# The recurrence's layer norm moved from token rows to feature columns, with square root, spreading and last product each one step later

## The chip, the cores and the metric

The kernel runs on one core of a Trainium2 chip. Its metric is the device time of one execution in microseconds (us), the median of several runs. Engines are named as in the profile: PE is TensorE (PEld its weight loads), DVE is VectorE, ACT is ScalarE, POOL is GpSimd, SP is SyncE.

## The reference, cut to what matters

```python
x = x + recurrence(layernorm(x))        # x: 16 x 128 x 128 (sequence, token, feature)
x = x + ffn(layernorm(x))               # attention of 16 heads, then one of 4 experts a token

def stack(x):                           # run forwards, and backwards on the flipped sequence
    h = x
    for i in range(4):                  # layers
        z, t = sigmoid(h @ Wz[i].T + bz[i]), tanh(h @ Wh[i].T + bh[i])
        s = linear_scan(1 - z, z * t)   # s[k] = a[k] * s[k-1] + b[k] along the tokens
        h = layer_norm(s + h if i else s) * gamma + beta   # mean and variance over 128 features
    return h
# recurrence = concat(forward, backward) @ fusion_W.T + fusion_b; both directions use the same weights
```

## The kernel before, in words

The 16 sequences are cut into four chunks of 512 tokens. A step k of a layer is one chunk in one direction (8 steps a layer, 32 in all); data lies with features on the 128 partitions and 512 tokens as columns. In layer 0 both directions share one gate product.

A step's work, in four instruction streams ordered by hand and tied by semaphores: TensorE multiplies the input by the gate weights (`gate_in`, L696/L701, 512 columns of f32); ScalarE takes sigmoid and tanh (`gates`, L1046, L1048); GpSimd clips the decay (`decay`, L463); VectorE makes the inflow (`inflow`, L1278) and scans (`scan`, L1290). The norm then works with tokens on partitions: TensorE turns the four tiles of 128 tokens of the scan and of its residual into rows (`to_rows`, L714, L718), VectorE takes statistics of each (`stats`, L1296), GpSimd makes coefficients for two steps at once with seven small operations and a power of -1/2 (`layer_norm`, L478 to L494, the power L488), ScalarE or VectorE normalises the rows (`norm`, L1056, L1308), TensorE turns them back (`to_cols`, L675) and ScalarE applies gamma and beta on the way out (`affine`, L1063). Two steps form a window; the norm trails the scan by one to three windows.

VectorE normalises all four chunks of the input ahead of layer 0. After the last step TensorE makes the fusion product of chunk 0 (`fusion`, L771), VectorE adds it to x, takes statistics and a 12-link chain of small operations and normalises (L360), TensorE turns the rows and makes keys and queries (L783, L787), VectorE spreads them over heads (L1514, L1521), and the first scores (L818) open attention, whose 16 sequences follow, then 19 tiles of the experts. In attention GpSimd adds the fusion bias to x (`add_bias`) and prepares later chunks.

## Time and profile before

| | us |
|---|---|
| median of 3 runs | 330.11 |
| lowest and highest of them | 327.94, 330.77 |
| span of the profiled execution | 324.6 |
| VectorE busy in it | 244.1 |
| TensorE busy in it | 247.6 |

The span runs from the first to the last instruction of the profiled execution; a run's time also holds what lies around it, here 5.5 us from span to median. Busy time of TensorE holds the modelled ends of its products, which overlap, so rates are read from the distance of starts. The granted clock is TensorE's, 1.00 for 2.4 GHz and 0.50 for 1.2 GHz.

### The profile page before, as it was taken

The numbers are of one execution on the slowest core, as the hardware profiler recorded it, in microseconds if no ns is written. First come the engines' busy times: TensorE is split into PE (matmuls) and PEld (weight loads), VectorE is DVE, ScalarE is ACT, GpSimd is POOL, SyncE is SP. The second block draws the span as 40 slices with busy tenths as digits, with TensorE's granted clock in tenths as the row PEclk, the third lists the DMA queues.
The fourth block names the chain that finished last, engine by engine and source line by source line (L and its number), as shares of the span: only waits on it lengthen the run. The fifth ranks groups of instructions, "written<-read, shape, count | busy, mean of one in ns | idle before, by whom it ended". The sixth has DMA issues, their size and how long they took to land.

```text
span 324.6 us, 7284 instructions
## 1 busy us (share of the span) xinstructions
PE 247.6 (76%) x2319; PEld 167.3 (52%) x2319; DVE 244.1 (75%) x670; ACT 187.5 (58%) x408; POOL 166.3 (51%) x349
## 2 busy tenths in 40 slices
PE   1567658686687866688799999799899978579960
PEld 1234425455455546354455556455555768479860
DVE  4996879989879797477457577859988778728881
ACT  3224598898977996545664765555556433325410
POOL 2315567656755566612384157566143254735674
PEclk9996699999988999559999999999999997979995
DMA  4799950000000000000000000010015254446600
GB/s 143 206 333 336 336 154 2 1 0 2 0 0 1 4 0 2 0 0 0 2 2 0 6 2 1 6 64 2 2 71 163 68 159 124 150 115 197 178 25 22
DMA packets 22011, 23.37 MB, mean 72 GB/s; under 512 B 1841, under 2 KB 18638, under 8 KB 21974
## 3 DMA queue, kind: packets, MB, share of 16 engines
q1 hardware_dynamic: 20598, 19.72, 21.3%
q0 software_dynamic: 1376, 3.18, 2.8%
q8 instruction: 19, 0.31, 0.4%
q14 instruction: 18, 0.15, 0.2%
HBM read 10.80 MB, written 12.29 MB: 71 GB/s over the span
## 4 chain that ended last, share of the span: by engine, by line
PE 32%; DVE 31%; POOL 15%; issue 11%; SPq 3%; DMA 3%; ACT 3%; DVEq 1%; POOLq 1%; ACTq 0%
PE scores L818 7%; POOL ln_tmp L488 6%; PE bank L867 6%; DVE pair_st L1296 5%; DVE early L1290 5%; DVE mneg L1414 3%; PE bank L675 2%; PE scores L966 2%; PE scores L834 2%; DVE early L360 2%; DVE sums L1422 1%; PE scores L701 1%; PE bank L981 1%; PE bank L771 1%; PE scores L838 1%
## 5 line engine op out<-in xcount | busy, mean ns | idle before, releaser
L1414 DVE TENSOR_REDUCE mneg<-scores 128x8 bf16<-128x1024 f32 x32 | 38.9, 1219 | 27.7 <-PE scores L818 27.7
L1150 ACT ACTIVATE probs<-scores 128x1024 f32<-128x1024 f32 x32 | 33.0, 1030 | 29.6 <-PE scores L838 29.5
L1290 DVE TENSOR_TENSOR_SCAN early<-a_both,bank 128x512 f32<-128x512 f32 x32 | 38.8, 1212 | 4.7 <-issue 4.4
L463 POOL TENSOR_SCALAR a_both<-early 128x508 f32<-128x508 f32 x32 | 19.7, 614 | 33.1 <-ACT early L1046 29.2
L675 PE MATMUL bank<-ident,early 128*128 128x128 f32 x136 | 24.7, 313 | 8.1 <-DVE early L360 3.5
L714 PE MATMUL scores<-ident,early 128*128 128x128 f32 x64 | 15.9, 313 | 17.5 <-DVE early L1308 16.5
L590 POOL DMA_INDIRECT sorted_rows<-pay,place x16 | 16.2, 1011 | 21.4 <-DVE place L1472 17.9
L488 POOL TENSOR_TENSOR ln_tmp<-ln_tmp,minus_half 128x8 f32<-128x8 f32 x16 | 26.4, 1649 | 1.3
L1046 ACT ACTIVATE early<-scores,gate_wT 128x512 f32<-128x512 f32 x28 | 20.0, 713 | 9.1 <-PE scores L696 3.5
L1056 ACT ACTIVATE early<-bank,pair_co 128x128 f32<-128x128 f32 x64 | 24.4, 487 | 0.7 <-POOLq L496 0.7
L1220 ACT ACTIVATE h_fwd<-scores,b_at 128x128 f32<-128x128 f32 x47 | 14.2, 364 | 18.2 <-PE scores L966 18.2
L966 PE MATMUL scores<-h_bwd,w_of 128*128 128x128 f32 x152 | 22.5, 295 | 2.7 <-issue 1.4
L675 PEld LDWEIGHTS bank<-ident,early 128*128 128x128 f32 x136 | 18.2, 160 | 11.9 <-DVE early L360 4.1
L714 PEld LDWEIGHTS scores<-ident,early 128*128 128x128 f32 x64 | 9.9, 163 | 27.4 <-issue 27.4
L1278 DVE SCALAR_TENSOR_TENSOR bank<-early,scores 128x512 f32<-128x512 f32 x28 | 19.2, 687 | 6.3 <-ACT scores L1048 5.6
L981 PE MATMUL bank<-w_s,h_fwd 128*128 x152 | 22.1, 293 | 2.3 <-DVE h_fwd L1582 2.3
L714 PE MATMUL bank<-ident,early 128*128 128x128 f32 x64 | 14.6, 297 | 11.0 <-ACT early L1056 11.0
L966 PEld LDWEIGHTS scores<-h_bwd,w_of 128*128 128x128 f32 x152 | 19.8, 204 | 5.0 <-issue 5.0
L981 PEld LDWEIGHTS bank<-w_s,h_fwd 128*128 128x128 f32 x152 | 20.1, 206 | 3.4 <-issue 3.4
L714 PEld LDWEIGHTS bank<-ident,early 128*128 128x128 f32 x64 | 9.4, 152 | 22.3 <-issue 21.5
L818 PE MATMUL scores<-k_even,q_cols 32*128 32x512 f32 x64 | 18.5, 702 | 3.1 <-DVE mneg L1414 1.6
L1144 ACT ACTIVATE mnegT<-bank,row 128x128 bf16<-128x128 f32 x64 | 18.3, 376 | 3.7 <-PE bank L853 3.6
(240 smaller groups left out, 694.3 us busy)
## 6 DMA issues: line engine op xcount, KB each, us to landing
sorted_rows<-blank SPq DMA_DIRECT2D x1, 8710.0 KB, 32.7
w_of<-in_L_ffn_W_dram SPq DMA_DIRECT2D x19, 256.0 KB, 3.0
late<-sorted_rows SPq DMA_DIRECT2D x15, 130.0 KB, 2.4
x_rows<-in_x_dram SPq DMA_DIRECT2D x4, 256.0 KB, 3.2
w_s<-in_L_ffn_W_dram SPq DMA_DIRECT2D x4, 256.0 KB, 4.1
x_rows<-sorted_rows SPq DMA_DIRECT2D x4, 130.0 KB, 2.4
ctx_rows<-in_ctx_dram SPq DMA_DIRECT2D x1, 256.0 KB, 3.4
ctx_rows<-in_L_ffn_b_dram SPq DMA_DIRECT2D x1, 256.0 KB, 32.5
```

The costliest lines, as they stand in the source:

```text
L463: pool.tensor_scalar(a_buf[d][:, (k // 2) % 2, :, keep], tiles(keep_buf[:, i, :])[:, :, keep], CLAMP_HI, CLAMP_LO, ALU.min, ALU.max).then_ ...
L488: pool.tensor_tensor(r, v, minus_half[:, :], ALU.pow).then_inc(s["ln_p"], 1)
L675: return pe.transpose(dst, src, ident[0:n, 0:n])
L714: last = pe.matmul(dst, s_buf[:, k % 4, t * P:(t + 1) * P], ident[:, :], is_transpose=True, start=True, stop=(n < STEPS))
L818: last = pe.matmul(scores[:, max_at(n, h) + i, :], q_cols[rows, g % 2, at], k_own[g % 2][rows, t, :, :].rearrange("p j c -> p (j c)"), sta ...
L966: last = pe.matmul(hidden_half(i, c), w1_of[:, i % W1_BUFS, cols], xs[:, i % 4, :], start=True, stop=True)
L981: last = pe.matmul(dst, hidT[:, i % 2, c * P:(c + 1) * P], w2_s[:, bass.ds(at + c * P, P)], start=False, stop=(c == FC - 1))
L1046: act.activation(keep_buf[:, i, :], src, ACT.Sigmoid, bias=w[:, P + 1:P + 2], scale=-sign).then_inc(s["keep_r"], dirs)
L1056: last = act.activation(n_buf[:, k % 4, i, :], rows_bank(k)[:, i * P:(i + 1) * P], ACT.Identity, scale=pair_co[:, slot, 0, at + i:at + i + 1],
L1150: act.activation(probs[:, n % 2, :, :].rearrange("p (i h j) q -> p h i j q", i=2, j=4)[:, h], exp_banks, ACT.Exp, scale=SCALE).then_inc(s[ ...
L1290: dve.tensor_tensor_scan(out_s, a, b, 0.0, ALU.mult, ALU.add).then_inc(s["s_ready"], 1)
L1414: dve.tensor_reduce(mneg[:, n % 2, h::2, 0:4], high_banks if max_at(n, h) else low_banks, AX.X, ALU.max, negate=True).then_inc(s["mx_r"], 1)
```

## The change

The norm stays with features on partitions. For a step n, with a matrix that subtracts the mean over features (`cen`, or `ncen` with the sign turned, or `cen_g` with gamma in it), TensorE makes the centred sum of scan and residual straight in PSUM: `residual_in` (from layer 1 on) and `center`, each a product of 512 columns. ScalarE writes its square and a copy (`square`: two activations of 512 columns). TensorE sums the squares over features by four products with a single column (`variance`), which leaves one variance for each token, tokens on partitions, 4 columns. VectorE adds epsilon while it takes them from PSUM (`spare`); GpSimd raises them to -1/2 (`root`, 128x4). TensorE spreads the roots over all partitions by turning a broadcast of each of the four columns (`spread`), and VectorE multiplies (`scale`) into the next layer's input. Gamma and beta go into the gate weights, the gate bias and the fusion weights, so the input of a layer is stored without them.

In the stream of TensorE a step m is now: `spread(m-3)`, `gate_in(m+2)`, `residual_in(m)`, `variance(m-1)`, `center(m)`. ScalarE: `square(m-1)`, sigmoid and tanh of m+2. GpSimd: `decay(m+2)`, `root(m-2)`. VectorE: `inflow(m)`, `spare(m-2)`, `scan(m)`, `scale(m-3)`. The statistics, the GpSimd chain, the turns to rows and back, `norm` and `affine` are gone. Chunks 1 to 3 of the input go through the same path as steps -3 to -1; chunk 0 is normalised by VectorE as before. The small weights and ctx are loaded from ScalarE's queue instead of SyncE's. At the joint GpSimd makes the front norm's coefficients in place of VectorE's chain; VectorE spreads only the first sequence's keys and queries over heads, GpSimd the other three. `add_bias` and the zeroing of v_z move from attention into the recurrence. The diff, cut to its core:

```diff
-FRONT_NORM, FIRST_NORM = (None, 0, 1, 3), (2, 4, 5, 6)
+FRONT_NORM, FIRST_NORM = (0, 1, 2, 4), (3, 5, 6, 7)
+AHEAD = 2
+XC = 3
+BEHIND = 3
+RING = 2
...
-        def rows_bank(k):
-            return bank[2 + k % 4]
-        cols_bank, b_bank = bank[6], bank[7]
-        def norm_done(l, k):
-            m = l * PAIRS + k // 2
-            if k % 2 == 0 and m % 2 == 0:
-                return "n_dve", m // 2 + 1
-            return "n_act", m + 1 + (m + k % 2) // 2
+        b_bank, var_bank = bank[7], bank[5]
+        NSTEP = LAYERS * STEPS
...
+        def cen_bank(n):
+            return bank[2 + n % RING]
+        def root_bank(n):
+            return bank[4 if n % 2 == 0 else 6]
...
+            def decay(n):
+                l, k = divmod(n, STEPS)
+                i = k % 4
+                wait(pool, "keep_r", n + (2 if l == 0 else 1))
+                wait(pool, "s_ready", n - (2 if l == 0 else 3))
+                for d in ((0, 1) if l == 0 else (k % 2,)):
...
-            def layer_norm(l, j):
...
+            def root(n):
+                e = n + XC
+                pool.wait_ge(s["var_r"], e + 1)
+                wait(pool, "spread_p", e - 1)
+                pool.tensor_tensor(root_rows[:, e % 2, :], var_rows[:, e % 2, :], minus_half[:, 0:TPC],
+                                   ALU.pow).then_inc(s["root_r"], 1)
...
+            root(-3)
+            decay(0)
+            for m in range(NSTEP - 1):
+                if m + AHEAD < STEPS:
+                    if m % 2 == 0:
+                        decay(m + AHEAD)
+                elif m + AHEAD < NSTEP:
+                    decay(m + AHEAD)
+                root(m - 2)
+                if m in (8, 12, 16, 20):
+                    add_bias((m - 8) // 4)
+                if m in (10, 14, 18, 22):
+                    zero_odd((m - 10) // 4)
...
+            def gate_in(n):
+                l, k = divmod(n, STEPS)
+                if l == 0:
+                    wait(pe, "b_r", n - 2)
+                    if n == 0:
+                        pe.wait_ge(s["x_cols"], 1)
+                    else:
+                        pe.wait_ge(s["scaled"], n // 2)
+                    if n == STEPS - 2:
+                        pe.wait_ge(s["prep_cols"], 5)
+                    pe.matmul(u_bank(k, True)[:, :], gate_wT[:, 0, 0:P], xT[:, chunk_of(k)],
+                              start=True, stop=True).then_inc(s["u_ready"], 2)
+                    return
+                if n == STEPS:
+                    pe.wait_ge(s["prep_cols"], 3)
+                    pe.wait_ge(s["fb_r"], 1)
+                pe.wait_ge(s["b_r"], n - 2 if n == STEPS else n - 1)
+                pe.wait_ge(s["scaled"], n - STEPS + XC + 1)
+                pe.matmul(u_bank(k, False)[:, :], gate_wg[:, l - 1, :], h[k % 2][:, chunk_of(k)],
+                          start=True, stop=True).then_inc(s["u_ready"], 1)
+            def residual_in(n):
+                wait(pe, "centred_r", n + XC - 1)
+                if n >= STEPS:
+                    pe.wait_ge(s["scaled"], n - STEPS + XC + 1)
+                    pe.matmul(cen_bank(n)[:, :], cen_g[:, :], h[n % 2][:, chunk_of(n)], start=True, stop=False)
+            def center(n):
+                if n < 0:
+                    pe.wait_ge(s["raw_r"], n + XC + 1)
+                    pe.matmul(cen_bank(n)[:, :], cen[:, :], raw_cols[:, n + XC, :], start=True, stop=True).then_inc(s["cen_p"], 1)
+                    return
+                pe.wait_ge(s["s_ready"], n + 1)
+                pe.matmul(cen_bank(n)[:, :], ncen[:, :], s_buf[:, n % 4, :], start=(n < STEPS), stop=True).then_inc(s["cen_p"], 1)
+            def variance(n):
+                e = n + XC
+                pe.wait_ge(s["sq_r"], e + 1)
+                wait(pe, "var_r", e)
+                for t in range(TPC):
+                    last = pe.matmul(var_bank[:, t:t + 1], squares[:, e % 2, t * P:(t + 1) * P], mean_col[:, :],
+                                     start=True, stop=True)
+                last.then_inc(s["var_p"], 1)
+            def spread(n):
+                e = n + XC
+                pe.wait_ge(s["root_r"], e + 1)
+                wait(pe, "scaled", e - 1)
+                dst = root_bank(n)
+                for t in range(TPC):
+                    last = turn(dst[:, t * P:(t + 1) * P], root_rows[:, e % 2, t:t + 1].to_broadcast([P, P]))
+                last.then_inc(s["spread_p"], 1)
...
+            center(-3)
+            center(-2)
+            variance(-3)
+            pe.wait_ge(s["x_norm"], 1)
+            for t in range(TPC):
+                last = turn(bank[7][:, t * P:(t + 1) * P], x0_rows[:, t, :])
+            last.then_inc(s["x_rowsT"], 1)
-            def window(l, j, first=0, last=PAIRS, layer0=False):
-                gate_in(l, 2 * j, layer0)
-                if first <= j - 1 < last:
-                    to_rows(l, 2 * j - 2)
-                if first <= j - 3 < last:
-                    to_cols(l, 2 * j - 6)
-                if not layer0:
-                    gate_in(l, 2 * j + 1)
-                if first <= j - 1 < last:
-                    to_rows(l, 2 * j - 1)
-                if first <= j - 3 < last:
-                    to_cols(l, 2 * j - 5)
-            for j in range(PAIRS):
-                window(0, j, layer0=True)
-                for c in ((1, 2), (3,), (), ())[j]:
-                    turn_x(c)
-                if j == 1:
-                    pe.wait_ge(s["fw_in"], 16)
-                    for a in range(2):
-                        last = turn(bank[6][:, a * P:(a + 1) * P], fw_rows[:, a, :])
-                    last.then_inc(s["prep_T"], 1)
-                    pe.wait_ge(s["prep_cols"], 3)
-            for l in range(1, LAYERS):
-                for j in range(PAIRS):
-                    window(l, j, first=-PAIRS)
+            gate_in(0)
+            residual_in(-1)
+            center(-1)
+            variance(-2)
+            def step(m):
+                spread(m - 3)
+                if m + AHEAD < STEPS:
+                    if m % 2 == 0:
+                        gate_in(m + AHEAD)
+                elif m + AHEAD < NSTEP:
+                    gate_in(m + AHEAD)
+                if m == NSTEP - 2:
+                    pe.wait_ge(s["b_r"], NSTEP - 1)
+                    fusion(0, bank[0])
+                residual_in(m)
+                if m == 3:
+                    prepare()
+                if m == 5:
+                    fusion_bias()
+                variance(m - 1)
+                center(m)
...
+            for m in range(NSTEP):
+                step(m)
+            spread(NSTEP - 3)
+            spread(NSTEP - 2)
+            variance(NSTEP - 1)
+            pe.wait_ge(s["centred_r"], NSTEP + XC - 1)
-            queries(0, bank[3])
+            queries(0, bank[1])
+            spread(NSTEP - 1)
...
+            def square(n):
+                e = n + XC
+                act.wait_ge(s["cen_p"], e + 1)
+                wait(act, "var_p", e - 1)
+                wait(act, "scaled", e - 2)
+                src, bias = cen_bank(n)[:, :], 0.0 if n < STEPS else cbeta[:, :]
+                act.activation(squares[:, e % 2, :], src, ACT.Square, bias=bias).then_inc(s["sq_r"], 1)
+                act.activation(centred[:, e % 3, :], src, ACT.Identity, bias=bias).then_inc(s["centred_r"], 1)
...
+            for m in range(NSTEP + 1):
+                square(m - 1)
+                n = m + AHEAD
+                gated = n < NSTEP and (n >= STEPS or n % 2 == 0)
+                if gated:
+                    keep_of(n)
+                if gated:
+                    tanh_of(n)
+                if m == NSTEP - 2:
+                    act.activation(sums[:, 0:TPC], ident[:, 0:TPC], ACT.Exp)
...
+            def spare(n):
+                e = n + XC
+                dve.wait_ge(s["var_p"], e + 1)
+                wait(dve, "root_r", e - 1)
+                dve.tensor_scalar(var_rows[:, e % 2, :], var_bank[:, 0:TPC], EPS, None, ALU.add).then_inc(s["var_r"], 1)
+            def scale(n):
+                e = n + XC
+                dve.wait_ge(s["centred_r"], e + 1)
+                dve.wait_ge(s["spread_p"], e + 1)
+                dst = xT[:, (e + 1) * CHUNK:(e + 2) * CHUNK] if n < 0 else h[n % 2][:, chunk_of(n)]
+                last = dve.tensor_tensor(dst, centred[:, e % 3, :], root_bank(n)[:, :], ALU.mult)
+                last.then_inc(s["scaled"], 1)
+            spare(-3)
+            for m in range(NSTEP - 1):
+                if m % 2 == 0 or m >= STEPS:
+                    inflow(m)
+                spare(m - 2)
+                scan(m)
+                scale(m - BEHIND)
...
+            inflow(NSTEP - 1)
+            spare(NSTEP - 3)
-            front = Norm(ch, x1_tile)
-            window(LAYERS - 1, PAIRS + 1, scans=False, before_norm=lambda: front.finish(ch, xn_tile, "xn_r"))
+            SharedNorm(FRONT_NORM[0], 0, x1_tile)
+            scan(NSTEP - 1)
+            scale(NSTEP - 1 - BEHIND)
+            spare(NSTEP - 2)
+            scale(NSTEP - 3)
+            dve.wait_ge(s["norm_co_r"], FRONT_NORM[0] + 1)
+            for i in range(TPC):
+                last = dve.tensor_scalar(xn[:, i, :], x1[:, i, :], norm_co[:, 0, 0, i:i + 1], norm_co[:, 0, 1, i:i + 1],
+                                         ALU.mult, ALU.add)
+            last.then_inc(s["xn_r"], 1)
+            scale(NSTEP - 2)
+            spare(NSTEP - 1)
...
-                last = dve.tensor_scalar(k_own[0][:, :, j, :], tiles(bank[2][:, :]), col(R_BK), own[:, j:j + 1],
+                last = dve.tensor_scalar(k_own[0][:, 0, j, :], bank[2][:, 0:P], col(R_BK), own[:, j:j + 1],
+                rest = slice(0 if g else 1, TPC)
```

## Rows read from the trace of the kernel before

**Rows 1.** The page's first part: busy time of each engine over the span.

```profile
PE 247.6 (76%) x2319; PEld 167.3 (52%) x2319; DVE 244.1 (75%) x670; ACT 187.5 (58%) x408; POOL 166.3 (51%) x349
```

**Rows 2.** Chain of waits, 54 to 81 us; shares by line, then one piece.

```profile
by line: POOL ln_tmp L488 30.5%; DVE early L1290 17.3%; DVE pair_st L1296 17.2%; issue 13.9%; POOL ln_tmp L478 3.9%; POOL ln_tmp L484 3.8%; POOL ln_tmp L486 3.8%; POOL ln_sum L479 3.2%; POOL ln_tmp L482 3.1%; POOL pair_co L493 2.9%; POOL a_
...
61.56 1.65 POOL ln_tmp L488
```

**Rows 3.** Busy time by stage: engines, granted clock (1.00 is 2.4 GHz), DMA, GB/s.

```profile
17.30:43.50 26.20, 17.73 (x59) 10.53 (x57) 21.03 (x59) 13.27 (x27) 11.62 (x28) 0.74 1.10 330
...
54.60:67.40 12.80, 9.26 (x56) 6.33 (x56) 11.69 (x28) 11.80 (x25) 8.32 (x20) 1.00 0.00 1
...
122.60:137.20 14.60, 9.32 (x51) 6.85 (x50) 8.26 (x38) 9.22 (x21) 8.52 (x39) 0.74 0.00 1
...
137.20:150.00 12.80, 11.29 (x51) 6.93 (x54) 9.64 (x14) 5.74 (x14) 3.17 (x3) 0.63 0.00 0
...
150.00:258.00 108.00, 100.15 (x1484) 58.45 (x1481) 78.56 (x161) 63.49 (x131) 50.22 (x89) 1.00 0.09 28
```

**Rows 4.** Timeline, steps of layer 2: start us, us, engine, line, operation.

```profile
63.64 1.02 PE L701 MATMUL scores<-h_bwd,gate_wT 128*128 128x512 f32 x2
...
64.50 0.27 PE L714 MATMUL scores<-ident,early 128*128 128x128 f32 x1
...
64.70 0.69 ACT L1046 ACTIVATE early<-scores,gate_wT 128x512 f32<-128x512 f32 x1
...
65.37 0.60 PE L675 MATMUL bank<-ident,early 128*128 128x128 f32 x4
...
65.47 0.61 POOL L463 TENSOR_SCALAR a_both<-early 128x508 f32<-128x508 f32 x1 [0.95 <-ACT early L1046]
...
65.81 1.02 PE L701 MATMUL scores<-h_fwd,gate_wT 128*128 128x512 f32 x2
...
70.40 0.61 POOL L463 TENSOR_SCALAR a_both<-early 128x508 f32<-128x508 f32 x1 [0.26 <-POOL pair_co L494]
...
71.09 1.22 DVE L1290 TENSOR_TENSOR_SCAN early<-a_both,bank 128x512 f32<-128x512 f32 x1 [0.42 <-issue]
```

**Rows 5.** Timeline of TensorE, products of few columns, 268 to 270 us.

```profile
268.81 0.38 PE L887 MATMUL bank<-before,ones_f 128*128 128x16 f32 x2
269.03 0.36 PE L889 MATMUL bank<-before,ones_f 128*128 128x4 f32 x2
```

**Rows 6.** GpSimd's power of 128x4, by source line: least, median, most ns.

```profile
L563 POOL TENSOR_TENSOR norm_tmp<-norm_tmp,minus_half x7: 1017/1039/1389, 154.9 to 265.0; 128x4 f32<-128x4 f32 x7
```

**Rows 7.** VectorE by line: scan, inflow (by the page), sum with a PSUM operand.

```profile
L1290 DVE TENSOR_TENSOR_SCAN early<-a_both,bank 128x512 f32<-128x512 f32 x32 | 38.8, 1212 | 4.7 <-issue 4.4
...
L1278 DVE SCALAR_TENSOR_TENSOR bank<-early,scores 128x512 f32<-128x512 f32 x28 | 19.2, 687 | 6.3 <-ACT scores L1048 5.6
...
L1394 DVE TENSOR_TENSOR x<-x_rows,bank x3: 676/676/677, 152.0 to 200.5; 128x512 f32<-128x512 f32 x3
```

**Rows 8.** Timeline, marks of start, recurrence, joint and attention.

```profile
8.50 1.12 PE L675 MATMUL scores<-ident,early 128*128 128x128 f32 x4 [2.12 <-DVE early L360]
...
10.46 2.04 PE L696 MATMUL scores<-early,gate_wT 128*128 128x512 f32 x2 [0.84 <-ACT early L1036]
...
39.32 1.83 PE L701 MATMUL scores<-h_fwd,gate_wT 128*128 128x512 f32 x2
...
117.59 1.02 PE L701 MATMUL scores<-h_bwd,gate_wT 128*128 128x512 f32 x2
...
131.88 1.11 DVE L360 TENSOR_SCALAR xn<-x,co 128x128 f32<-128x128 f32 x4
...
140.31 2.71 PE L818 MATMUL scores<-k_even,q_cols 32*128 32x512 f32 x8 [1.51 <-DVE k_even L1514]
...
149.72 0.70 PE L818 MATMUL scores<-k_even,q_cols 32*128 32x512 f32 x2
```

**Rows 9.** Timeline of ScalarE: the load of its function table.

```profile
0.80 1.28 ACT L1020 ACT_TABLE_LOAD   x1 [0.80 <-PEq L1648]
```

More of the change, by code:

```diff
@@ L677, in _, with fusion_bias @@
+            def fusion_bias():
+                pe.wait_ge(s["b_r"], 6)
+                pe.wait_ge(s["prep_cols"], 5)
+                pe.wait_ge(s["consts"], 1)
+                for a in range(2):
+                    last = pe.matmul(bank[0][:, 0:P], ones_f[:, :], fw_beta[:, a, :], start=(a == 0), stop=(a == 1))
+                last.then_inc(s["fb_p"], 1)
             pe.wait_ge(s["ident_done"], 4)
```

466 lines of the change are left out of this document (160 added, 306 removed).

## The prediction, made before the changed kernel ran

> **What bounds the kernel now.** I read four views, from coarse to fine. The busy shares first [rows 1]: TensorE 76%, VectorE 75% of the span, so no engine is full over the whole and the limits must be sought by stage. The windows by stage next [rows 3]: in a layer of the recurrence VectorE works 11.69 of 12.80 us and ScalarE 11.80, TensorE 9.26 with its modelled ends counted; in attention TensorE shows 100.15 of 108.00. Third, the chain of waits inside the recurrence [rows 2]: GpSimd's power L488 alone holds 30.5% of the chain, 1.65 us a time, with the scan and the statistics of VectorE behind it. So the recurrence is a loop through GpSimd's coefficients, the next decay, VectorE's scan and its statistics, with VectorE nearly full. Its pace: gate product 8 starts at 39.32, gate product 31 at 117.59 [rows 8], 78.27 us for 23 steps, 3.40 us a step. Last, the timeline at the marks of the joint [rows 8]: from gate product 31 to the first scores at 140.31 pass 22.7 us, and the granted clock there is 0.74, then 0.63 [rows 3].
>
> The change removes what this chain shows. The question is what the new step costs on the engine that had room, TensorE, and which waits close a new loop.
>
> **TensorE's step.** A product of 512 f32 columns keeps TensorE from 63.64 to 64.50, 0.86 us at the full clock [rows 4]; the duration in the row, 1.02, contains the end that overlaps the next. Four turns take from 65.37 to 65.81, 0.44 [rows 4]. Before, a step is one product and twelve turns: 0.86 + 3 x 0.44 = 2.18 us. After, from layer 1 on, it is three products (gate, residual, centring), 3 x 0.86 = 2.58; the spreading, four turns, 0.44; and four variance products of one column. None of these stands in the trace. The nearest rows are products of 16 and 4 columns with the same 128x128 f32 weights, 0.22 us from start to start (268.81 to 269.03) [rows 5], so there the columns are not what counts. Below, a turn's 0.11 (one weight load instead of two); above, 0.22. I take 0.22, the row nearest in kind: 0.88 in all. Sum 2.58 + 0.44 + 0.88 = 3.90 us, already above 3.40.
>
> **The loop of a step.** The orders close a ring that is nearly the same length. `spread(m-2)` opens TensorE's step m+1, ahead of `gate_in(m+3)`. It needs `root(m-2)`, which GpSimd's order puts behind `decay(m+2)`. That waits for the sigmoid of m+2, and that for `gate_in(m+2)`. Moving root and spreading one step later doesn't open the ring, because every step passes through it once. Its terms: gate product to sigmoid 63.64 to 64.70, 1.06; sigmoid to decay 64.70 to 65.47, 0.77; decay 0.61 [rows 4]; power of 128x4 1.04, the median [rows 6]; from GpSimd to the waiting engine 0.08 (70.40 + 0.61 to 71.09), spreading 0.44 [rows 4]. Sum 4.00 us. ScalarE's square and copy don't lengthen it: the centring product ends TensorE's step, so its result comes 1.06 after its start, 1.30 ahead of the next gate product at the least, and two activations of at most 0.69 each are done when that product is.
>
> So a step takes the larger of 3.90 and 4.00. I take 4.00, with 3.90 (ring shorter than its rows) and 4.3 (0.06 more at each of its five handovers, and gaps in TensorE's queue) as ends. VectorE is no bound: scan 1.21, inflow 0.69, scaling 0.68 [rows 7] and a small read of PSUM, under 0.3, make under 2.9 us. Nor is ScalarE: four activations, 2.8 at most. The work taken from VectorE (statistics, a quarter of the normalising) therefore saves nothing once TensorE and the ring are late. 23 steps x (4.00 - 3.40) = **+13.8 us** (+11.5 to +20.7).
>
> **Start and layer 0.** Three chunks no longer pass through VectorE ahead of the first scans. But chunk 0's turn now stands in TensorE's queue behind two centring products and a variance group. Before, that turn ran at 8.50 at the lower clock level (four turns, 1.12) and the first gate product at 10.46 [rows 8]. After, I let the centrings begin at 8: 2 x 0.86, 0.88, the turn 0.44 with its copy 0.7, the wait for the square some 0.2 to 1; then gate, sigmoid, two decays, scan, and `scale(-3)`, for which gate product 2 waits: 1.06 + 0.77 + 1.22 + 1.3 + 0.7. That puts gate product 2 near 17.2 at the full clock, 3.6 later if the products before it run at half; I take 19. A pair of layer-0 steps then has its own ring: 1.06 + 0.77 + 1.22 (both directions' decays) + 1.04 + 0.08 + 0.44 + variance 0.88 + centring 0.86 + next spreading 0.44 = 6.79 us. Three of these, the weight preparation in step 3 (five small products and two turns, 1.3) and the bias product in step 5 (0.4) bring gate product 8 to 41.1, against 39.32: **+1.7 us**. Ends: -2 (full clock throughout) and +7 (one pair at half, as the clock of 0.74 in 17.3 to 43.5 [rows 3] makes possible).
>
> **The joint.** Counted from gate product 31: spreading ends at 4.0, the fusion's 8 products of 0.22 at 5.8, residual and variance(29) at 7.5. VectorE waits there in `spare(29)`; queued behind it are the front norm's sum and statistics, the last scan and, through that, the last centring. Sum 0.68, statistics 0.9, scan 1.2 end at 10.7, centring at 11.6. GpSimd's coefficients and root(30) run beside, to 13.3. The normalised rows are there at 13.9 (1.1 for four tiles, L360 [rows 8]), turned at 14.6, copied at 15.3; keys and queries 1.72 end at 17.1, the copy of queries brings the first scores to 18.0. VectorE's spreading over heads shrinks to a quarter and lies under the queries. 18.0 against 22.7: **-4.7 us** (-7 to -2). The 12-link chain and the wait for keys over all of k_even go; the late centring and roots come in their place.
>
> **After the first scores.** From the first scores to those of the third sequence, before takes 140.31 to 149.72 at a clock of 0.63 [rows 3, 8]; TensorE comes to it from continuous work now and I expect it near full, which takes **-1.5 us** (0 to -3). GpSimd's spreading over heads of three sequences, some 4 us new, ends about when the second sequence's scores want it. `add_bias` and the zeroing leave attention: nothing, as TensorE fills that stage [rows 3]; 1 us if it isn't so. The small loads on ScalarE's queue cover each other with the input's: nothing, up to 1 us either way. Experts: untouched.
>
> **Sum.** 13.8 + 1.7 - 4.7 - 1.5 = +9.3 us on the profiled span, 324.6 to 333.9. The runs' median lies 5.5 above the span, and I keep that: 330.1 + 9.3 = **339.4 us**.
>
> **Rivals.** First, *products cheaper than the row*: if a 512-column product kept TensorE only x us, the ring is 3.14 + x and TensorE's own step 1.32 + 3x. At x = 0.43 (the second half of each product hidden behind the next) the ring rules, 3.57: 23 x 0.17 - 4.5 = -0.6, **329.5 us**, not slower. It decides from x = 0.46 down (step 3.60: no change); slower by over 1% needs x above 0.60. For it speaks that no two such products stand back to back in these rows; against it, that 0.86 holds with turns right behind, and those can't begin before the array is free. The Trainium skill, TensorE: Matmul & The Clock Gate, section Back-to-back issue gap, gives 131 ns as the sustained distance of products of 512 columns; with four passes for f32 (FP8 and Floating Point Precision, TensorE Precision Notes) an estimate of x is 0.52, a step of 3.66 and 331.6 us. The row shows 0.86, and I weigh that rule lightly. Chance of this rival, any x below 0.60, 0.13.
>
> Second, *table loads*: if Square isn't in the function table that holds sigmoid and tanh, each step has two loads of 1.28 [rows 9]. One lies between copy and sigmoid and pushes the ring to about 5.0; ScalarE itself has 2.8 + 2.56 = 5.3. 23 x 1.9 - 4.5 = +39, **369 us**. Against it: before, Identity runs between sigmoid and tanh without a load. The Trainium skill, ScalarE: Activation LUTs, section Table sets, says that cheap functions are filler in every set; no run here shows it for Square. Chance 0.05.
>
> **Chances and range.** Forecast 0.82. Its ends: recurrence 3.90, early start, short joint and the clock's gain together give about 328; the other ends 355; both at once are unlikely, so 331 to 350 for the forecast alone. With the first rival the range is 330 to 350; table loads stay out. 1% (3.3 us) is about what a measurement of this kernel tells from no change: slower 0.74 + 0.05 = 0.79; same 0.06 + 0.09 = 0.15; faster 0.02 + 0.04 = 0.06.
>
> **What would show it.** Right: gate products 8 to 31 some 92 us apart, TensorE over 90% busy there at a granted clock near 1, idle mostly ahead of the spreading and released by GpSimd; VectorE idle over a quarter of each step; single-column products 0.22 apart. Wrong: a distance under 3.6 us a step, VectorE full as before, or centring directly behind the residual in less than 0.6. Loads of the table inside the recurrence would show the second rival. A start in which gate product 8 comes after 47 would mean that I mis-sized layer 0.

## The result: 5.7% slower, and the profile after

The changed kernel takes 351.68 us (median of 4 runs, 346.04 to 358.76) against 329.39 in the same session. Ratios, here and in the table of experiments, compare only the runs within 1.5% of the fastest of their kernel (here 346.04 and 349.21, on average 347.6), while medians are of all runs and the profiled execution, 354.15 us with a span of 352.4, is left out of the ratio. It is 1.0567, 95% interval 1.0476 to 1.0658. Forecast were 339.4 us and a range of 330 to 350: the two compared runs lie inside it, near its upper end, the median of all four lies 1.7 above it, and the rise of 18 to 19 us is about twice the 9.3 forecast.

The page's first part, which answers to [rows 1]: TensorE has taken over the work, VectorE has lost 9% of its own.

```profile
PE 306.6 (87%) x2519; PEld 199.0 (56%) x2519; DVE 222.3 (63%) x515; ACT 175.6 (50%) x354; POOL 162.0 (46%) x279
```

Busy time by stage (layer 0, layers 1 to 3, joint, first scores, attention), with the columns of [rows 3]:

```profile
20.00:51.90 31.90, 28.42 (x106) 19.22 (x107) 13.72 (x22) 14.09 (x30) 9.65 (x12) 0.66 0.76 223
...
60.30:146.10 85.80, 85.80 (x380) 49.08 (x379) 55.07 (x84) 51.66 (x83) 41.17 (x50) 1.00 0.00 1
146.10:166.00 19.90, 18.30 (x94) 11.70 (x92) 11.49 (x27) 8.74 (x15) 9.15 (x15) 0.91 0.00 0
166.00:177.80 11.80, 9.12 (x41) 6.10 (x41) 7.80 (x11) 2.73 (x10) 5.78 (x9) 0.75 0.01 1
177.80:286.00 108.20, 100.39 (x1481) 58.49 (x1481) 78.11 (x161) 63.08 (x131) 47.23 (x87) 1.00 0.09 27
```

The marks, set against [rows 8] and my terms, say where 27.8 us of span came from:

```
                                  before   after   difference   forecast
gate product 8                     39.32   51.93      +12.6        +1.7
gate product 8 to 31               78.27   94.20      +15.9       +13.8
gate product 31 to first scores    22.72   19.86       -2.9        -4.7
to the third sequence's scores      9.41   11.84       +2.4        -1.5
the rest                                               -0.3         0
```

These are single executions. In other profiles with the same code at the place, gate product 8 came at 48.36 and 50.03 (51.59 in a kernel that only fills a wait at the start with idle turns, "the filled start" below), gate products 8 to 31 took 93.99 to 94.26, the joint 18.17 and 18.18, and the way to the third sequence's scores 9.11 and 9.23. So the loss in layer 0, 9.0 us at the least, and that in the recurrence recur; the extra 1.7 us of the joint and the +2.4 behind it belong to this execution.

The recurrence went nearly as summed. Most of the miss lies ahead of it, in layer 0. One step of layer 2 in the timeline of the changed kernel (columns as in [rows 4]), from one gate product to the next:

```profile
101.18 1.02 PE L690 MATMUL scores<-h_fwd,gate_wg 128*128 128x512 f32 x2
...
102.04 1.02 PE L698 MATMUL scores<-h_fwd,cen_g 128*128 128x512 f32 x2
...
102.24 0.69 ACT L1069 ACTIVATE early<-scores,gate_b 128x512 f32<-128x512 f32 x1 [0.21 <-PE scores L690]
...
102.90 0.95 PE L715 MATMUL bank<-mean_col,squares 128*128 128x1 f32 x8
103.01 0.61 POOL L467 TENSOR_SCALAR a_both<-early 128x508 f32<-128x508 f32 x1 [2.38 <-ACT early L1069]
103.70 1.02 POOL L475 TENSOR_TENSOR root_rows<-var_rows,minus_half 128x4 f32<-128x4 f32 x1
103.71 1.10 PE L707 MATMUL scores<-early,ncen 128*128 128x512 f32 x2
...
104.77 0.65 PE L664 MATMUL bank<-ident,root_rows 128*128 128x128 f32 x4
...
105.26 1.02 PE L690 MATMUL scores<-h_bwd,gate_wg 128*128 128x512 f32 x2
```

The ring can be read off: gate product to sigmoid 1.06, to the decay 0.77, to the root 0.69, to the spreading 1.07, to the next gate product 0.49: 4.08 us, where I had summed 4.00. Beside it TensorE's own work is 0.86 + 0.86 + 0.81 + about 0.9 + 0.49, within 0.2 us of the ring. No view of this profile tells the two apart well: the windows show TensorE busy for 85.80 of 85.80 us, and the chain of waits from 80 to 107 us names nothing but TensorE:

```profile
by line: PE scores L707 23.1%; PE scores L690 22.3%; PE scores L698 22.3%; PE bank L715 17.4%; PE bank L664 16.0%
```

Only the table of waits from 60 to 146 us shows the other side, TensorE's weight loader held by the root 21 times (us in all, times, longest):

```profile
POOL a_both L467 <- ACT early L1069: 43.0, 21, 2.4
...
PEld bank L664 <- POOL root_rows L475: 16.6, 21, 0.8
```

### The profile page after: what moved, and what is told of

Its sections match the earlier page's. It is cut to its first block, busy times and chain, and to the rows that moved or that the text cites. A ratio compares the mean times of both kernels' runs of the same rounds, so it can differ in the third digit from the quotient of the medians.

```text
span 352.4 us, 7525 instructions
## 1 busy us (share of the span) xinstructions
PE 306.6 (87%) x2519; PEld 199.0 (56%) x2519; DVE 222.3 (63%) x515; ACT 175.6 (50%) x354; POOL 162.0 (46%) x279
## 4 chain that ended last, share of the span: by engine, by line
PE 55%; DVE 14%; issue 14%; POOL 6%; DMA 4%; ACT 2%; ACTq 1%; SPq 1%; DVEq 1%; POOLq 0%
PE scores L849 7%; PE scores L707 6%; PE bank L898 6%; PE scores L698 6%; PE scores L690 5%; PE bank L715 5%; PE bank L664 5%; DVE mneg L1398 3%; POOL root_rows L475 2%; PE bank L800 2%; DMA late<-sorted_rows 2%; PE scores L865 2%; PE scores L995 1%; DMA vec_rows<-in_L_ffn_b_dram 1%; PE scores L869 1%
## 5 line engine op out<-in xcount | busy, mean ns | idle before, releaser
L715 PEld LDWEIGHTS bank<-mean_col,squares 128*128 128x128 f32 x280 | 40.0, 208 | 16.8 <-issue 14.4
L475 POOL TENSOR_TENSOR root_rows<-var_rows,minus_half 128x4 f32<-128x4 f32 x35 | 35.5, 1017 | 15.8 <-DVE var_rows L1321 13.4
L707 PE MATMUL scores<-early,ncen 128*128 128x512 f32 x64 | 39.0, 694 | 0.0
L664 PEld LDWEIGHTS bank<-ident,root_rows 128*128 128x128 f32 x140 | 17.2, 153 | 34.1 <-POOL root_rows L475 28.5
L715 PE MATMUL bank<-mean_col,squares 128*128 128x1 f32 x280 | 36.4, 251 | 0.0
L1084 ACT ACTIVATE squares<-scores,cbeta 128x512 f32<-128x512 f32 x24 | 16.5, 687 | 34.2 <-PE scores L707 34.2
L1321 DVE TENSOR_SCALAR var_rows<-bank 128x4 f32<-128x4 f32 x35 | 5.6, 161 | 40.5 <-PE bank L715 40.5
L664 PE MATMUL bank<-ident,root_rows 128*128 128x128 f32 x140 | 25.2, 308 | 6.0 <-POOL root_rows L475 6.0
L1069 ACT ACTIVATE early<-scores,gate_b 128x512 f32<-128x512 f32 x28 | 19.2, 687 | 16.0 <-PE scores L690 7.7
```

The lines of the kernel that those rows point to most:

```text
L475: pool.tensor_tensor(root_rows[:, e % 2, :], var_rows[:, e % 2, :], minus_half[:, 0:TPC], ALU.pow).then_inc(s["root_r"], 1)
L664: return pe.transpose(dst, src, ident[0:n, 0:n])
L707: pe.matmul(cen_bank(n)[:, :], ncen[:, :], s_buf[:, n % 4, :], start=(n < STEPS), stop=True).then_inc(s["cen_p"], 1)
L715: last = pe.matmul(var_bank[:, t:t + 1], squares[:, e % 2, t * P:(t + 1) * P], mean_col[:, :], start=True, stop=True)
```

## Experiments

The theory after the result: in layers 1 to 3 the ring through GpSimd's queue (root behind the next decay) sets the pace; in layer 0 the same queue makes TensorE wait, and its products beside these waits run at the lower clock and take twice as long. Rivals: TensorE's own three products set the pace; layer 0 is late because of the start; the last miss is GpSimd working beside VectorE. All measured, "step" in layers 1 to 3 (a single long step stands behind a plus), the last columns as in the table above. The lines below "sum on GpSimd" add one edit each:

```
                                  median  ratio to before         gate 8  8 to 31  step       to scores  to third
the change                        351.68  1.057 (1.048 to 1.066)   51.93    94.20  4.09           19.86     11.84
root first                        335.15  1.022 (1.015 to 1.028)   40.08    88.16  3.91           18.00     11.83
no residual                       350.40  1.070 (1.063 to 1.076)   48.36    94.00  4.09           19.07     11.83
both                              315.42  0.958 (0.950 to 0.966)   40.28    70.13  3.05           16.28      9.12
heads on VectorE                  350.30  1.065 (1.057 to 1.073)   50.03    93.99  4.09           19.76     10.00
filler turns in layer 0           352.91  1.069 (1.058 to 1.081)   48.34    94.26  4.09           18.18     11.42
root first in layer 0 alone       339.38  1.031 (1.025 to 1.037)   40.25    91.94  4.09           18.17      9.23
start filler on the change        350.20  1.064 (1.058 to 1.071)   51.59    94.00  4.09           18.18      9.11
sum on GpSimd, root first         334.61  1.003 (0.997 to 1.008)   46.78    78.40  3.05 to 4.42   20.18     11.83
  and heads on VectorE            330.08  1.002 (0.997 to 1.007)   45.73    78.41  3.05 to 4.41   20.98     11.18
  and chores moved                330.62  1.002 (0.998 to 1.007)   45.18    73.48  3.05 to 3.21 + 4.91  22.45  11.18
  and tail on TensorE             322.00  0.982 (0.976 to 0.987)   40.03    74.90  3.05 to 3.21 + 6.23  18.79  11.23
  and start filler                321.52  0.980 (0.975 to 0.985)   43.54    73.45  3.05 to 3.20 + 4.91  18.79   8.44
```

**Root first.** GpSimd's order alone:

```diff
 for m in range(NSTEP - 1):
+    root(m - 2)
     if m + AHEAD < STEPS:
...
-    root(m - 2)
```

> One edit: GpSimd's order puts the root of step m-2 ahead of the decay of step m+2. If the ring (gate product, sigmoid, decay, root, spreading, next gate product) sets the pace of layers 1 to 3, it is cut here, and a step falls from 4.09 us to TensorE's own 3.88: gate product 8 to 31 in 89 to 90 us instead of 94.2, and layer 0 loses the 1.56 us in which TensorE waits for the root in every second step, so some 2 to 8 us more. In all 5 to 12 us faster than the changed kernel. If TensorE's five groups of products set the pace by themselves, a step stays at 4.09 and the time within 1%.

The ratio falls from 1.057 to 1.022, some 11.5 us (the medians lie 16.5 apart), from two calls exchanged in a queue. The step becomes 3.91, my sum of TensorE's own work, 3.90, within a hundredth. But of the distance between the two profiled spans, 18.5, the steps give only 6.0, and 2.3 of these lie in the first two, whose norm is still layer 0's; 11.9 come from layer 0 and 1.9 from the joint (1.3 are lost elsewhere).

**No residual, and both.** Both kernels leave the residual out of the norm of layers 1 to 3, so their result is another; only their times are of use.

```diff
-pe.matmul(cen_bank(n)[:, :], cen_g[:, :], h[n % 2][:, chunk_of(n)], start=True, stop=False)
...
-pe.matmul(cen_bank(n)[:, :], ncen[:, :], s_buf[:, n % 4, :], start=(n < STEPS), stop=True).then_inc(s["cen_p"], 1)
+pe.matmul(cen_bank(n)[:, :], ncen[:, :], s_buf[:, n % 4, :], start=True, stop=True).then_inc(s["cen_p"], 1)
```

> The residual product of 512 columns is left out in layers 1 to 3 (the norm then sees the scan alone), which takes 0.86 us from each of TensorE's steps and nothing from the ring. Ring: a step stays between 4.0 and 4.1 us and TensorE waits for the root about 1 us in each; the time within 1%, or slower if the waits bring its clock down. TensorE alone as the bound: a step of 3.0 to 3.2, gate product 8 to 31 in 70 to 74 us, some 20 us faster.

> Both edits: root ahead of decay, and no residual product (left out of the norm in layers 1 to 3). If ring and TensorE stand next to each other as bounds, only both edits together bring the step down: 3.0 to 3.2 us (TensorE's own 3.02, VectorE's 2.8 behind it), gate product 8 to 31 in 70 to 74 us, over 20 us faster than the changed kernel. If some third thing holds the step (a buffer, VectorE's wait for the variances), it stays above 3.6.

Without its third product, but with the old order, the step stays 4.09 to the hundredth, and the wait comes into view in the timeline of that kernel:

```profile
96.92 0.65 PE L664 MATMUL bank<-ident,root_rows 128*128 128x128 f32 x4 [0.82 <-POOL root_rows L475]
97.41 1.02 PE L690 MATMUL scores<-h_fwd,gate_wg 128*128 128x512 f32 x2
```

With both edits the step is 3.05, 0.86 below 3.91: one product. So the ring set the pace, with TensorE's own work 0.2 us shorter; the edits alone free 6.0 and 0.2 us of the 94.2, the two together 24.1. That settles ring against TensorE. In the kernel without the residual the granted clock was 1.00 from 56 to 120 us, with that wait in every step.

**Root first in layer 0 alone.** The same exchange for `m < STEPS` only.

> The changed kernel with root(m-2) ahead of decay(m+2) on GpSimd in layer 0 alone; layers 1 to 3 keep the changed kernel's order. Theory (most of the difference to my sum arose in layer 0, where TensorE waited for the root and ran at the lower clock): gate product 8 comes at 40 to 41 as in the kernel with the new order everywhere, the step of layers 1 to 3 stays 4.09 (94 us from gate product 8 to 31), and the total is 338 to 342. Rival (the order in layers 1 to 3 is what gained in that kernel, and layer 0 varies by itself): gate product 8 at 46 or later, total 346 or more.

As the theory had it: gate product 8 at 40.25, step 4.09, 339.38 us, a ratio of 1.031 for 1.057 (some 8.6 us). 11.7 of the 12.6 us that layer 0 had cost in the profile are gone with the order on GpSimd. Windows of 4 us, columns as before; first the changed kernel:

```profile
20.00:24.00 4.00, 3.64 (x11) 2.64 (x12) 0.27 (x2) 1.24 (x2) 0.65 (x2) 0.50 1.09 336
24.00:28.00 4.00, 4.00 (x13) 2.44 (x14) 2.31 (x4) 1.88 (x4) 2.58 (x3) 0.50 1.09 336
28.00:32.00 4.00, 4.00 (x10) 2.34 (x11) 2.26 (x4) 1.09 (x2) 0.00 (x0) 0.52 1.09 336
32.00:36.00 4.00, 2.44 (x13) 1.37 (x13) 1.33 (x2) 2.32 (x4) 2.55 (x4) 1.00 1.09 336
36.00:40.00 4.00, 4.00 (x26) 3.02 (x25) 2.61 (x4) 1.02 (x5) 0.67 (x1) 0.83 1.11 277
```

then the one with the new order in layer 0:

```profile
20.00:24.00 4.00, 4.00 (x12) 2.61 (x11) 1.33 (x2) 1.24 (x2) 1.87 (x3) 0.50 1.09 336
24.00:28.00 4.00, 4.00 (x20) 2.79 (x19) 2.53 (x5) 2.44 (x6) 1.38 (x2) 0.80 1.09 336
28.00:32.00 4.00, 4.00 (x27) 3.08 (x26) 2.97 (x6) 2.85 (x6) 2.24 (x3) 1.00 1.09 335
32.00:36.00 4.00, 4.00 (x27) 2.99 (x26) 2.31 (x4) 2.62 (x8) 1.01 (x1) 1.00 1.09 332
36.00:40.00 4.00, 4.00 (x24) 2.84 (x24) 3.62 (x7) 4.00 (x8) 2.90 (x4) 1.00 1.10 299
```

Both begin at half the clock (0.50 is 1.2 GHz), after a wait for the first scaling (1.11 and 2.11 us). With the new order it is back at 1.00 from 28 us. In the changed kernel it is back only from 32 us, though TensorE's rows show no wait over 0.1 us in between (centring from 23.76 for 1.85 us, spreading from 25.73; what holds the clock there stays open), and a wait of 1.56 us for the root (2.44 of 4.00 busy) is followed by 0.83 and lower. The Trainium skill, TensorE: Matmul & The Clock Gate, section HAM oscillation — how this bites in real kernels, describes a loop in which a wait for DMA at each turn throws TensorE back to the lower clock, and advises an order of the loop that keeps it at the higher; the windows after the root's wait agree.

A wait doesn't always do it. In the kernel without the residual, whose layer 0 is the changed kernel's own, the third pair has the same wait, and its rows stay at the higher rate:

```profile
45.24 0.65 PE L664 MATMUL bank<-ident,root_rows 128*128 128x128 f32 x4 [1.56 <-POOL root_rows L475]
...
46.98 1.10 PE L706 MATMUL scores<-early,ncen 128*128 128x512 f32 x2
```

That pair took 7.46 us. With root first it takes 5.86; in the changed kernel's profile, at half rate behind the wait, 10.88. So the exchange shows that GpSimd's order makes the loss; how much of it is the wait and how much the clock is read from rows, and what decides the clock stays open.

**Filler turns in layer 0.**

```diff
 def step(m):
+    if m % 2 == 1 and m < STEPS:
+        wait(pe, "scaled", m - 1)
+        for i in range(12):
+            turn(root_bank(m - 3)[:, P * (i % 4):P * (1 + i % 4)], cen[:, :])
     spread(m - 3)
```

> The changed kernel with twelve idle 128x128 turns put on TensorE ahead of the spreading in every odd step of layer 0, into a bank that nobody reads at that time (their result is not used). Theory (in layer 0 the waits of TensorE for the root cost twice: once as waits, and again because the granted clock falls to 0.69 with them and the products behind run at half rate): the granted clock between 20 and 45 us rises towards 0.9, the layer's products take 0.86 us again, and gate product 8 comes earlier than 51.93, between 44 and 49, although work was added; the total falls by 2 to 8 us. Rival (the ring through GpSimd alone sets layer 0, the clock beside it costs nothing): gate product 8 stays at 51.9 or comes later by up to 0.2 us for each turn that falls outside the waits, 52 to 60, and the total is the same or up to 8 us longer.

Inconclusive. The clock between 20 and 45 us was 0.80, and gate product 8 came at 48.34; but the kernel without the residual, whose layer 0 is the changed kernel's own, had 48.36 without any filler, and the time did not fall (352.91). The same code of layer 0 ended at 51.93, 48.36 and 50.03 in three profiles. That the lower clock comes from the waits rests on the windows above, not on this run.

**Start filler on the change.** TensorE also waits 0.6 to 0.9 us for the vectors at 8 us; the fill is eight turns of the identity.

```diff
+for i in range(8):
+    turn(bank[6][:, 0:P], ident[:, :])
 pe.wait_ge(s["vec_in"], 16 * 9)
```

> The changed kernel, with nothing but the eight turns ahead of the wait for the vectors. Theory (the ring through GpSimd makes layer 0's waits whatever the start was): the first gate product comes earlier by up to 2 us, but TensorE still waits for the root in each pair and the clock falls, gate product 8 at 46 to 52; total 344 to 352. Rival (the start's lower rate is what my sum of layer 0 missed): gate product 8 at 40 to 42, total 338 to 342.

The centrings run at the higher rate (1.88 us together), the first gate product starts at 13.99, and gate product 8 still at 51.59: the start is not the cause here. With root first the start does count: the profiles whose centrings took 3.62 us together, three of those with the sum on GpSimd, had gate product 8 at 45.18 to 46.78, those with 1.88 us at 40.03 to 40.28.

**Heads on VectorE.** GpSimd's share of the spreading over heads of chunk 0 is given back.

```diff
-last = dve.tensor_scalar(q_own[0][:, 0, j, :], q_cols[:, 0, 0:P], own[:, j:j + 1], None, ALU.mult)
+last = dve.tensor_scalar(q_own[0][:, :, j, :], tiles(q_cols[:, 0, :]), own[:, j:j + 1], None, ALU.mult)
```

> One part undone: VectorE spreads keys and queries of the whole chunk over heads again, GpSimd no longer takes three quarters. If VectorE's 2.33 us for a quarter of the queries come from GpSimd working on the same memory beside it, these fall to the 1.66 us that the whole took before, and the stretch from the first scores to those of the third sequence shrinks from 11.8 to 10 us or less; the first scores come 1.6 us later, since the keys take 3.0 instead of 1.36. Net within 1%. If the clock of 0.75 alone makes that stretch, it stays at 11.8 and the first scores still come later: some 2 us slower.

First to third scores took 10.00 in place of 11.84, and the first scores came after 19.76; that is 1.6 us later, as expected, when it is set beside the 18.18 of the kernel with the filled start. VectorE's spreading of the queries, in the changed kernel and then in this one:

```profile
168.31 2.33 DVE L1505 TENSOR_SCALAR q_even<-q_cols,own 128x128 f32<-128x128 f32 x4
```

```profile
166.09 1.67 DVE L1503 TENSOR_SCALAR q_even<-q_cols,own 128x512 f32<-128x512 f32 x4
```

A quarter of the elements took longer, beside GpSimd's 128x384 (2.28 and 2.27 us back to back). The Trainium skill, SBUF — State Buffer, section Who interferes with whom, says that the two engines share a pair of ports as an exclusive lock; the rows agree. But that is 0.7 us. The larger part is again the clock: the kernel with root first in layer 0 alone has the same slow spreading and the same wait of TensorE, and 9.23 us (9.11 with the filled start). From gate product 31 to the third scores these two take 27.40 and 27.29 us, this kernel 29.76, so giving the heads back is not shown to gain. What follows that wait there:

```profile
156.29 0.22 PE L887 MATMUL bank<-ident_bf,mneg 128*128 128x128 bf16 x1 [2.65 <-DVE mneg L1401]
156.55 1.13 PE L852 MATMUL scores<-k_even,q_cols 32*128 32x512 f32 x4
157.61 0.49 PE L803 MATMUL bank<-fwT,h_fwd 128*128 128x128 f32 x2
...
159.59 0.70 PE L852 MATMUL scores<-k_even,q_cols 32*128 32x512 f32 x2
```

and in the changed kernel:

```profile
171.91 0.27 PE L884 MATMUL bank<-ident_bf,mneg 128*128 128x128 bf16 x1 [2.68 <-DVE mneg L1398]
172.11 2.08 PE L849 MATMUL scores<-k_even,q_cols 32*128 32x512 f32 x4
174.12 0.80 PE L800 MATMUL bank<-fwT,h_fwd 128*128 128x128 f32 x2
...
177.83 1.07 PE L849 MATMUL scores<-k_even,q_cols 32*128 32x512 f32 x2
```

The same instructions take 3.04 and 5.72 us. Why the clock held once and fell once after nearly the same wait, these runs don't settle.

**Towards a faster version.** Since ring and product must go together, the residual went to GpSimd, with `h` stored times gamma so that a subtraction suffices:

```diff
+def add(n):
+    pool.tensor_tensor(s_buf[:, n % 4, :], h[n % 2][:, chunk_of(n)], s_buf[:, n % 4, :],
+                       ALU.subtract).then_inc(s["sum_r"], 1)
...
     root(m - 2)
+    add(m)
...
+last = dve.scalar_tensor_tensor(out=dst, in0=centred[:, e % 3, :], scalar=col(R_GAMMA),
+                                in1=root_bank(n)[:, :], op0=ALU.mult, op1=ALU.mult)
```

> The changed kernel with GpSimd issuing root(m-2) ahead of decay(m+2), and with the residual of layers 1 to 3 off TensorE: VectorE's scaling multiplies by gamma too, and GpSimd subtracts the scan's result from the layer's input (128x512) between root and decay; the whole computation is there. Theory (once the order on GpSimd opens the ring, the step is the sum of TensorE's own products, and with the residual product gone it can go to the 3.05 us that the same kernel without any residual showed): the step in layers 1 to 3 is 3.1 to 3.5 us, bounded by GpSimd's own 1.02 + 0.77 + about 1.27 = 3.06 and by VectorE's work slowed beside it; gate product 8 to 31 takes 71 to 80 us, and the total is 316 to 326 us, below both kernels. Rival (GpSimd, now busy throughout a step, is a ring of its own or holds VectorE up): 3.8 us or more per step, total 333 or more, no better than the new order alone.

> The one before, and VectorE spreads the heads of the first chunk whole, as in the kernel with that edit alone. Theory: the two gains are in different stretches and add up: first to third sequence's scores 10 us in place of 11.8, total 1 to 2 us below the run with the sum on GpSimd alone. Rival (TensorE's clock or GpSimd's other work there takes it back): equal within 1 us.

Only level with the kernel before, where 316 to 326 us had been expected, and the heads on VectorE saved 0.65 us of their stretch, not 1.8. Between 60 and 110 us every second step took 3.05, the others 3.7 or 4.4. GpSimd's groups from 60 to 100 us in the first of the two (busy, mean ns, idle before):

```profile
L475 POOL TENSOR_TENSOR root_rows<-var_rows,minus_half 128x4 f32<-128x4 f32 x12 | 12.2, 1021 | 0.5
L484 POOL TENSOR_TENSOR early<-h_fwd,early 128x512 f32<-128x512 f32 x6 | 7.6, 1275 | 0.0
...
L491 POOL TENSOR_TENSOR x_rows<-x_rows,fb_bc 128x512 f32<-128x512 f32 x3 | 3.8, 1273 | 0.2
L498 POOL MEMSET v_z<- 128x542 f32 x3 | 1.7, 552 | 0.2
```

The last two lines are chores that used to be hidden: GpSimd was the bound now, so each of them lengthened a step. The chores were moved, the bias additions behind `residual(0)`, the clearings into layer 0:

```diff
-if m in (8, 12, 16, 20):
-    add_bias((m - 8) // 4)
+if m == STEPS - 1:
+    add_bias(0)
...
 residual(0)
+for c in range(1, NG):
+    add_bias(c)
```

> The kernel with the sum on GpSimd and the heads on VectorE, and GpSimd's four additions of the fusion bias (1.27 each) and four clearings of half of v_z (0.55 each), which stand between steps 8 and 22, moved: the clearings and the first addition into layer 0, the other three additions behind the first chunk's residual in the stage after the recurrence. Theory (in the run before, GpSimd was 37.3 of 40 us busy between 60 and 100 us, and only the steps with one of these chores took 3.7 to 4.4 us, those without 3.05 to 3.2): every step takes 3.05 to 3.2, gate product 8 to 31 takes 70 to 74 us in place of 78.4, and the total is 320 to 325, a ratio of 0.975 to 0.99, below the kernel before. Rival (the long steps come from the sum's place in GpSimd's queue, whatever else is there): 3.3 us or more per step still, ratio 1.00.

Half of it came true: all but one of the steps take 3.05 to 3.21 (the third, where the moved addition now stands, 4.91), 4.9 us less in all, but the ratio is the same. Against root first alone, the profile shows gate product 8 late by 5.1 and the joint longer by 4.5. The joint begins so:

```profile
128.68 1.42 PE L718 MATMUL scores<-early,cen 128*128 128x512 f32 x2 [1.41 <-POOL early L484]
...
135.84 2.06 PE L824 MATMUL scores<-xnT,wk_s 128*128 128x512 f32 x2
```

TensorE waits for GpSimd's last sum, and the keys run at half rate afterwards. (The wait need not be the cause: the changed kernel's keys took 2.05 us in its own profile and 1.10 with the filled start, after waits for the root of 1.26 and 1.27.) Its other wait in the joint, for the root, is 1.56 us here and 1.27 in the kernel with both edits, whose joint took 16.28. So the last two residuals returned to TensorE, which has room there:

```diff
+if n >= NSTEP - 2:
+    pe.matmul(cen_bank(n)[:, :], cen[:, :], h[n % 2][:, chunk_of(n)], start=True, stop=False)
```

> The kernel with the chores moved, and the residual of the last two steps given back to TensorE, as two products added in its bank; the whole computation is there. Theory (in the run before, the step was 3.05 to 3.2 us as expected, and its gain went into the stage behind: 22.5 us from gate product 31 to the first scores in place of 16.3 to 18, because TensorE waited 1.41 us for GpSimd's last sum and then ran at the lower clock until the scores): that stage takes 17 to 19.5 us, and the total falls by 3 to 5 us, to a ratio of 0.985 to 0.99 against the kernel before. Rival (TensorE's other waits there, for the root and for the norm of the first chunk, drop the clock by themselves): the stage stays above 21 us and the ratio at 1.00.

> The one before, and eight turns of the identity on TensorE ahead of its wait for the vectors' DMA at about 8 us, whose result is overwritten. Theory (the start has two outcomes: where TensorE waits 0.6 to 0.8 us there, the first two centring products take 3.62 or 1.88 us together, and the pairs of layer 0 follow at the lower or the higher rate, gate product 8 at 45 to 52 or at 40): with the wait filled, the centring takes 1.9 us in the profile, gate product 8 comes at 40 to 41.5, and the ratio falls by another 0.01 to 0.015. Rival (what happens in layer 0 does not hang on this wait): the same time as without the turns, within 0.5%, and the same spread.

322.00 us, 0.982 of the kernel before: the first version that computes everything and is faster than it (0.976 to 0.987, so a gain of 2% is not certain). The joint is 18.79 and its keys are back at the higher rate:

```profile
129.40 1.10 PE L828 MATMUL scores<-xnT,wk_s 128*128 128x512 f32 x2
```

Not all of the gain is this edit's: in this profile gate product 8 stood at 40.03, in the one before at 45.18, with the same code up to there; against that, its long third step took 6.23 in place of 4.91, at half rate behind the same wait of 1.70 us. The start filler then changed nothing that can be told (0.980, intervals overlap): the fill ran at half rate itself (1.92 us for eight turns) and delayed the first gate product to 15.21.

## Where the prediction failed, and where it held

The direction, the mechanism in layers 1 to 3 and the size there were right; the sum was too low by about half of the rise, since its term for layer 0 was mis-sized. That the compared runs still lie inside the range is in part luck: layer 0 alone passed its own far end of +7, and what kept the sum low enough is that the other terms stayed within theirs where the clock held.

- **TensorE's step, 3.90.** Right: 3.91 measured once the ring is open. The single-column products, which I had bounded by 0.11 and 0.22, take 0.20 each (eight half products from 102.90 to 103.71), and 0.86 holds for products of 512 columns behind each other (101.18, 102.04, 102.90).
- **The ring, 4.00.** Right in its links, 4.09 in sum; +15.9 for +13.8 and within its ends. That moving root and spreading one step later doesn't open it held; that exchanging two calls of GpSimd's queue does, I had not looked for.
- **Start and layer 0, +1.7.** This step failed. Gate product 2 came at 20.36 for my 19. The pairs have the links that I gave them, but I priced them at the full clock, with "one pair at half" as the far end. They took, in the profile, 10.59, 10.10 and 10.88 where the same links give 6.8, 8.1 and 7.2 with the weight preparation and the bias product: 9.5 us, nearly all of it in rows at half rate (gate to sigmoid 2.14 for 1.06, centring 1.85 for 0.86, spreading 0.85 for 0.44). With the 1.36 that is the 10.8 us by which 41.1 was passed; in the other profiles of this code 41.1 was passed by 7.3 and 8.9. The one pair whose rows ran at the full rate throughout, the third without the residual, took 7.46 for my 7.2: the ring was right, its clock was not. The two roots of the third pair show why it waits, behind two decays that wait for the newest gate product:

```profile
41.05 1.54 PE L682 MATMUL scores<-early,gate_wT 128*128 128x512 f32 x2
...
43.45 1.30 POOL L467 TENSOR_SCALAR a_both<-early 128x508 f32<-128x508 f32 x2 [6.79 <-ACT early L1069]
...
44.84 2.00 POOL L475 TENSOR_TENSOR root_rows<-var_rows,minus_half 128x4 f32<-128x4 f32 x2
...
45.91 1.11 PE L664 MATMUL bank<-ident,root_rows 128*128 128x128 f32 x4 [1.56 <-POOL root_rows L475]
...
49.23 2.05 PE L707 MATMUL scores<-early,ncen 128*128 128x512 f32 x2
...
51.93 0.80 PE L690 MATMUL scores<-h_fwd,gate_wg 128*128 128x512 f32 x1
```

- **The joint, 18.0.** Right at the full clock: 18.00 with root first, 18.18 with the filled start. In the profiled run the keys and queries ran at half rate, 19.86.
- **After the first scores, -1.5.** Too good: I expected TensorE near the full clock, and that GpSimd's share of the heads costs nothing. Where the clock held, the stretch took 9.11 and 9.23 us, -0.3 and -0.2; in the profiled run, at the lower clock, 11.84, +2.4. The spreading of the heads alone was 0.7 us longer for the two engines beside each other.
- **Products cheaper than the row.** Did not occur. The Trainium skill's sustained distance of 131 ns for 512 columns, which I had set beside the row, doesn't hold here: 0.86 us over the four passes of my estimate is 215 ns each, which is what the same section (TensorE: Matmul & The Clock Gate, Back-to-back issue gap) gives for a single product at the higher clock. The row decided rightly.
- **Table loads.** None in the recurrence; Square runs between tanh and Identity without one.

Of what I had named as signs, these came: 94.2 us between the marks for 92, VectorE busy 55.07 of 85.80, single-column products 0.20 apart for 0.22, and the one against me, gate product 8 after 47. That TensorE idles ahead of the spreading shows only on its weight loader. Two sums of mine were off. The 5.5 us that I put around the span are not there: each run of the kernel before lies about 1.7 above its own span, so the profiled execution of 324.6 was a short one, and the changed kernel's run lies 1.75 above its span. And the low ends of my terms add up to 329.6, not 328.

## What to carry to other kernels

Price a stage in which TensorE waits at both clock levels, and let the range hold the lower one for the whole stage: here the two waits for the root were 1.56 us each, and rows at half rate cost 9.5 us in the three pairs, while a wait of 0.82 us in every step of layers 1 to 3 left the clock at 1.00. Before a step is moved, write down the order of the in-order queue that it lands in; what stands one place behind a wait can close a ring, and two calls exchanged were worth 3.5% of the time. When two limits are 0.2 us apart, an edit against either shows little, and only both together tell; and a gain can make a cheap chore elsewhere the next bound.

## What the runs showed of the hardware

GpSimd working 36.8 of 40 us beside VectorE's scans (60 to 100 us, chores moved) did not slow either: the scan took 1.22 us (1.21 in the kernel before), and GpSimd's 128x512 subtraction 1.27 throughout. And products can run at half rate while the records of the granted clock show 1.00. The halves of the centring products ahead of layer 0 (least, median, most ns) with root first, then without the residual, the same code at that place and a granted clock of 1.00 from 8 to 14 us in both:

```profile
L704 PE MATMUL scores<-early,cen x6: 592/592/595, 9.4 to 15.1; 128*128 128x512 f32 x6
```

```profile
L703 PE MATMUL scores<-early,cen x6: 592/1061/1061, 9.7 to 17.0; 128*128 128x512 f32 x6
```

So the rate is better read from the distance of starts than from the clock's column. What decides between the two starts stays open; the fill of the wait ahead of them ended once with either.
